# Before the first attention of a two-block layer: group 1's head norms directly behind group 0's, groups 2 and 3 behind the stream's begin with a root on VectorE alone, head tiles in four banks

## The chip, the cores and the metric

One Trainium2 chip, one core of it. The metric is the device time of one execution in microseconds. The kernel is one launch, written by hand for each engine: TensorE (PE) multiplies and transposes, VectorE (DVE) and ScalarE (ACT) compute, GpSimd (POOL) does a few copies, SyncE (SP) issues the DMAs. Every engine works through its own list in order, and the lists meet in semaphores. Runs of the kernel before lie between 849.14 and 851.42 us.

## The reference

Two layers on x of 2 batches x 1024 tokens x 128 features. Only the first layer's attention and feed-forward bear on the change.

```python
# layer 0, on xn = layernorm(x)
h = layernorm(xn) * ln_w + ln_b
q, k, v = heads(h @ qkv_w.T + qkv_b)          # 16 heads of 8 features
q = q / max(norm(q), 1e-12);  k = k / max(norm(k), 1e-12)
attn = softmax(q @ k.T * sqrt(8));  out = attn @ v
x1 = x + xn + out @ out_w.T + out_b
# the feed-forward, every operand in blocks of 16 rounded to FP4 values times a scale
g = fp4(xn) @ fp4(w_gate).T;  u = fp4(xn) @ fp4(w_up).T
x1 = x1 + fp4(silu(g) * u) @ fp4(w_down).T
# layer 1: attention linear in the tokens, then 160 experts (top 8) and a shared one, on layernorm(x1)
```

## The kernel before

The 2048 tokens are 16 tiles of 128, four tiles to a group: groups 0 and 1 are the first batch, groups 2 and 3 the second. (In the kernel's and the change's words "batch 1's second group" is group 1, and "batch 2" is groups 2 and 3.)

*Ahead of the attention.* Layer norms, transposes `h_T` (L1128) and projections `qkv` (L1136) run group by group. ScalarE's `heads` (L415) copies q and k of a tile out of PSUM and squares them. VectorE's `square_sums` (L716) adds the squares of a group into `ss`, ScalarE's `head_roots` (L435) takes the square root, and VectorE's `split_heads` (L722) makes the inverse root (`inverse_root`, L648: a reciprocal and one Newton step), scales q and k with it and halves each into two f16 parts (tile HL). `head_rows` (L734) lays one tile's parts out in Q4 and K4. TensorE transposes a tile into a PSUM bank (`heads_T`, L1149: banks 6 and 7 in turn), and ScalarE or VectorE copies it into KT and QT (`head_T`, L439 and L744; even tiles ScalarE, odd tiles VectorE). Four tiles pass like this before the attention begins.

*The attention as a stream.* Scores come in units of 512 columns, three units to a trio, 171 trios. `scores(g)` (L1166) computes trio g on TensorE into three of the banks 0 to 5 once exponential g - 2 is done; `exponential(g)` (L448) takes it on ScalarE into the tile E. `values(st)` (L1182) multiplies four units of E with VS into bank 6; eight `values` steps, 8m to 8m + 7, make output m, and `output(m)` (L767), a copy on VectorE of bank 6 into the tile OS, must be done before `values(8m + 8)` begins. Where a `values` step stands is set by `after(st)` (L251): step 8 behind the scores of trio 14, steps 16 and 17 of trio 25, steps 24 and 25 of trio 36, step 32 of trio 46.

*What fills the rest of TensorE.* Bank 7 is shared by everything else, one filling at a time, behind the scores and values of the trio named in `SHADE_AT` (L259 to L269): head tiles 4 to 7 ("h"), the inputs' transposes ("x", into HT), the weights' ("w"; 2 is the down weights, into dnT), batch 2's keys and queries ("k", "q"), gate and up products ("g", "u"), and an output's transpose ("o"). TensorE waits for the bank to have been read by VectorE, which has one instruction for each filling, in the same order. If a filling stands at trio g, its reader cannot run before TensorE has come to trio g.

*VectorE's order* is written out (L836 to L964). In the stream it holds, besides the readers of bank 7: `split_heads` and `head_rows` of groups 1, 2 and 3 (`second_heads`, L831), the rounding to FP4 of weights and inputs (`quantise_down` L799, `quantise_gate_up` L805, `quantise_x` L810, each ten operations that use the tiles qy and qe, where the squares lie as well), the outputs (`output`) and their divisions (`divide`, L756), and the hidden layer of the feed-forward.

The order of TensorE ahead of the stream is at L1285 to L1308, that of ScalarE at L460 to L482. The functions that the diff touches, with their callers:

## Time and profile before

| | |
|---|---|
| runs (us) | 849.14, 850.41, 851.42; median 850.41 |
| span of the profiled execution, first to last instruction | 848.8 us |
| the profiled execution's own time | given by its span alone; the median of the runs is 1.6 us above it |
| busy: PE, DVE, ACT | 800.9 (94%), 710.2 (84%), 691.4 (81%) us |
| first to last exponential of the stream | 38.70 to 293.4 us |
| mean granted TensorE clock | 0.986 |

```profile
PE   5688999999999899899999999999999999999997
...
DVE  7879676366568858859999999999999999999997
ACT  4779898999999756558888888888888888888885
...
PEclk9989999999999999899999999999999999999999
```

These four rows of the profile's page cut the span into 40 slices of 21.2 us; a digit is the busy share of a slice in tenths, and PEclk the granted TensorE clock in tenths of full speed (2.4 GHz). Slices 2 to 14 are the attention's stream; from slice 19 on the experts run, with every engine near full. Busy matmuls include waits inside TensorE's pipeline, so a 9 is no sign that nothing is to be had. In the timelines below a row is a run of like instructions: start, length in us, engine, line, operation, output and inputs with shapes, how many, and in brackets how long the engine stood before and what ended that.

### The profile page before, as it was taken

The numbers are of one execution on the slowest core, as the hardware profiler recorded it, in microseconds if no ns is written. First come the engines' busy times: TensorE is split into PE (matmuls) and PEld (weight loads), VectorE is DVE, ScalarE is ACT, GpSimd is POOL, SyncE is SP. The second block draws the span as 40 slices with busy tenths as digits, with TensorE's granted clock in tenths as the row PEclk, the third lists the DMA queues.
The fourth block names the chain that finished last, engine by engine and source line by source line (L and its number), as shares of the span: only waits on it lengthen the run. The fifth ranks groups of instructions, "written<-read, shape, count | busy, mean of one in ns | idle before, by whom it ended". The sixth has DMA issues, their size and how long they took to land.

```text
span 848.8 us, 15935 instructions
## 1 busy us (share of the span) xinstructions
PE 800.9 (94%) x4516; PEld 518.2 (61%) x4516; DVE 710.2 (84%) x1531; ACT 691.4 (81%) x1157; POOL 31.7 (4%) x41
## 2 busy tenths in 40 slices
PE   5688999999999899899999999999999999999997
PEld 3422222222222298758888888888888888888885
DVE  7879676366568858859999999999999999999997
ACT  4779898999999756558888888888888888888885
POOL 1700000000000003100000000000000000000000
PEclk9989999999999999899999999999999999999999
DMA  4000000000000000058878788788888888888883
GB/s 126 1 1 1 1 2 1 1 1 1 2 1 1 1 1 14 28 144 215 202 203 208 201 202 208 200 203 208 200 202 210 199 203 207 201 204 207 200 202 93
DMA packets 66777, 99.89 MB, mean 118 GB/s; under 512 B 29270, under 2 KB 45942, under 8 KB 66742
## 3 DMA queue, kind: packets, MB, share of 16 engines
q1 hardware_dynamic: 66742, 99.44, 47.8%
q8 instruction: 20, 0.33, 0.2%
q14 instruction: 15, 0.12, 0.0%
HBM read 97.04 MB, written 2.36 MB: 117 GB/s over the span
## 4 chain that ended last, share of the span: by engine, by line
PE 72%; DVE 13%; ACT 8%; issue 4%; DVEq 2%; DMA 0%; ACTq 0%
PE PS L1520 9%; PE PS L1522 9%; PE PS L1513 9%; PE PS L1514 9%; PE PS L1515 9%; PE PS L1521 9%; ACT E L453 7%; PE PS L1192 6%; PE PS L1178 2%; PE PS L1241 2%; PE PS L1144 2%; PE PS L1492 1%; PE PS L1495 1%; PE PS L1329 1%; PE PS L1146 1%
## 5 line engine op out<-in xcount | busy, mean ns | idle before, releaser
L593 ACT ACTIVATE SI<-PS 128x512 f32<-128x512 f32 x320 | 191.7, 599 | 79.2 <-PE PS L1515 78.8
L453 ACT ACTIVATE E<-PS 128x1536 f32<-128x1536 f32 x171 | 233.8, 1521 | 15.5 <-PE PS L1178 15.1
L1080 DVE TENSOR_TENSOR HM<-SI,CWB 128x512 f32<-128x512 f32 x320 | 221.5, 692 | 18.5 <-ACT SI L593 0.7
L1085 DVE TENSOR_TENSOR HLo<-HM,HH 128x512 fp32r<-128x512 f32 x320 | 218.8, 684 | 0.1
L400 ACT ACTIVATE HH<-HM 128x512 fp32r<-128x512 f32 x320 | 199.5, 623 | 0.3 <-DVE HM L1080 0.2
L1192 PE MATMUL PS<-E,VS 128*32 128x512 f32 x1024 | 137.9, 620 | 2.5 <-ACT E L453 1.3
L1513 PE MATMUL PS<-XH,wgH 128*128 128x512 f32 x320 | 133.1, 416 | 0.0
L1520 PE MATMUL PS<-HH,wdH 128*128 128x512 f32 x320 | 128.1, 400 | 0.9 <-DVE HLo L1085 0.9
L1522 PE MATMUL PS<-HH,wdL 128*128 128x512 f32 x320 | 126.4, 395 | 0.0
L1515 PE MATMUL PS<-XH,wgL 128*128 128x512 f32 x320 | 126.3, 395 | 0.0
L1514 PE MATMUL PS<-XL,wgH 128*128 128x512 f32 x320 | 126.2, 394 | 0.0
L1521 PE MATMUL PS<-HLo,wdH 128*128 128x512 f32 x320 | 125.0, 391 | 0.0
L1178 PEld LDWEIGHTS PS<-QT,KT 32*128 32x128 f16 x512 | 16.5, 91 | 114.3 <-ACT E L453 95.8
L1178 PE MATMUL PS<-QT,KT 32*128 32x512 f16 x512 | 67.2, 390 | 11.9 <-ACT E L453 10.5
L1520 PEld LDWEIGHTS PS<-HH,wdH 128*128 128x128 f32 x320 | 60.2, 188 | 16.2 <-DVE HLo L1085 2.4
L1522 PEld LDWEIGHTS PS<-HH,wdL 128*128 128x128 f32 x320 | 60.0, 188 | 15.3
L1515 PEld LDWEIGHTS PS<-XH,wgL 128*128 128x128 f32 x320 | 60.1, 188 | 14.2
L1521 PEld LDWEIGHTS PS<-HLo,wdH 128*128 128x128 f32 x320 | 60.3, 188 | 13.7
L1514 PEld LDWEIGHTS PS<-XL,wgH 128*128 128x128 f32 x320 | 60.5, 189 | 10.8
L1513 PEld LDWEIGHTS PS<-XH,wgH 128*128 128x128 f32 x320 | 60.1, 188 | 11.0 <-ACT SI L593 0.6
L1192 PEld LDWEIGHTS PS<-E,VS 128*32 128x32 f32 x1024 | 21.8, 109 | 37.9 <-issue 36.3
L1070 DVE TENSOR_TENSOR wgL<-PS,wgH 128x128 fp32r<-128x128 f32 x80 | 22.6, 283 | 8.6 <-ACT wdH L400 4.6
(231 smaller groups left out, 848.3 us busy)
## 6 DMA issues: line engine op xcount, KB each, us to landing
CWB<-combine_weights SPq DMA_DIRECT2D x320, 256.0 KB, 4.0
wg_raw<-in_L_ffn_w_gate_dram SPq DMA_DIRECT2D x80, 64.0 KB, 4.0
wd_raw<-in_L_ffn_w_down_dram SPq DMA_DIRECT2D x80, 64.0 KB, 3.7
X<-in_L_attn_x_dram SPq DMA_DIRECT2D x4, 256.0 KB, 4.0
combine_weights<-CWT SPq DMA_DIRECT2D x2, 512.0 KB, 2.9
out_dram<-X SPq DMA_DIRECT2D x4, 256.0 KB, 2.9
combine_weights<-CWT SPq DMA_DIRECT2D x2, 128.0 KB, 3.7
qkvw_raw<-in_L_attn_qkv_w_dram SPq DMA_DIRECT2D x1, 192.0 KB, 3.3
```

The lines of the kernel that those rows point to most:

```text
L400: return nc.scalar.activation(dst, src, ACT.Copy)
L453: nc.scalar.activation(E[:, g % RING, 0:w, :], PS[:, 3 * (g % 2):3 * (g % 2) + w, :], ACT.Exp, scale=SCALE0).then_inc(S["exp_act"], 1)
L593: nc.scalar.activation(SI[:, slot % 2, :], bank(4 + slot % 2), ACT.Silu).then_inc(S["s_act"], 1)
L1080: TT(HM[:, slot % 4, :], SI[:, slot % 2, :], CWB[:, q, half, CH * c:CH * c + CH], ALU.mult)\
L1085: TT(HLo[:, slot % 4, :], HM[:, slot % 4, :], HH[:, slot % 4, :].bitcast(F32), ALU.subtract)\
L1192: last = MM(PS[32 * c:32 * c + 32, 6, :], VS[:, s, k, c, :], E[:, u // 3 % RING, u % 3, :], start=(k == 0), stop=(k == NB - 1), skip_group ...
L1513: MM(o, wgH[:, q, :], XH[:, c], start=True, stop=False)
L1514: MM(o, wgH[:, q, :], XL[:, c], start=False, stop=False)
L1515: MM(o, wgL[:, q, :], XH[:, c], start=False, stop=True).then_inc(S["g_pe"], 1)
L1520: MM(o, wdH[:, q, :], HH[:, s, :], start=False, stop=False, skip_group_check=True)
L1521: MM(o, wdH[:, q, :], HLo[:, s, :], start=False, stop=False, skip_group_check=True)
L1522: MM(o, wdL[:, q, :], HH[:, s, :], start=False, stop=stop, skip_group_check=True)\
```

## The change

`split_heads` becomes `scale_heads` and `halve_heads`. Group 1's norm, scaling and halving move ahead of the stream, where the square sums of groups 2 and 3 stood; those two move behind the reading of head tiles 4 to 7 and ahead of `quantise_down`. For groups 2 and 3 the inverse root is made by VectorE alone, from a seed by integer shift and three Newton steps, and ScalarE's two square roots for them go. Head tiles 0 to 3 go through banks 6, 7, 2 and 3, TensorE's waits for the copies between them go, and the projections of group 3 are spread among the transposes. Of the four "h" fillings two stand a trio later and one a trio earlier; the twelve from x(0) to w(1) stand 2 to 7 trios later; from trio 54 the table is unchanged. `output(2)` and `output(3)` move up in VectorE's list.

```diff
@@ -41,6 +41,7 @@
     BLK = 16
     GRID_MAX = 6.0
     MAGIC = 1.5 * 2.0 ** 22
+    ROOT_SEED = 0x5F3759DF
     TIE_DOWN = 1.0 - 2.0 ** -22
 
     H1, HD1 = 4, 32
@@ -228,6 +229,7 @@
         def one(a, j, form):
             return a[bass.ds(j, 1)].rearrange(form)
 
+        HEAD_BANK = (6, 7, 2, 3)
         AHEAD = 4
         STEPS = 2 * NC
 
@@ -256,9 +258,9 @@
 
 
 
-        SHADE_AT = {1: ("h", 4), 2: ("h", 5), 5: ("h", 6), 7: ("h", 7), 18: ("x", 0), 23: ("w", 2), 26: ("o", 0),
-                    30: ("k", 0), 34: ("o", 1), 35: ("x", 1), 40: ("q", 0), 42: ("w", 0), 43: ("k", 1), 45: ("g", 0),
-                    46: ("g", 1), 50: ("w", 1), 54: ("o", 2), 56: ("u", 0), 58: ("g", 2), 60: ("o", 3), 61: ("q", 1),
+        SHADE_AT = {2: ("h", 4), 3: ("h", 5), 5: ("h", 6), 6: ("h", 7), 22: ("x", 0), 30: ("w", 2), 33: ("o", 0),
+                    37: ("k", 0), 40: ("o", 1), 41: ("x", 1), 45: ("q", 0), 46: ("w", 0), 47: ("k", 1), 48: ("g", 0),
+                    50: ("g", 1), 52: ("w", 1), 54: ("o", 2), 56: ("u", 0), 58: ("g", 2), 60: ("o", 3), 61: ("q", 1),
                     63: ("u", 1), 64: ("g", 3), 65: ("o", 4), 67: ("u", 2), 70: ("g", 4), 72: ("u", 3), 74: ("g", 5),
                     75: ("k", 2), 76: ("u", 4), 78: ("u", 5), 80: ("o", 5), 82: ("x", 2), 83: ("g", 6), 84: ("o", 6),
                     86: ("g", 7), 90: ("u", 6), 94: ("k", 3), 96: ("q", 2), 99: ("q", 3), 102: ("g", 8), 103: ("u", 7),
@@ -439,7 +441,7 @@
             def head_T(t):
                 k = t % NB
                 act.wait_ge(S["qkT_pe"], t + 1)
-                src = bank(6 + t % 2).bitcast(F16).rearrange("p (w n t) -> p w n t", w=2, n=NHG)
+                src = bank(HEAD_BANK[t]).bitcast(F16).rearrange("p (w n t) -> p w n t", w=2, n=NHG)
                 copy(KT[:, :, P * k:P * k + P], src[:, 1, :, :])
                 copy(QT[:, :, P * k:P * k + P], src[:, 0, :, :]).then_inc(S["qkT_act"], 1)
 
@@ -471,11 +473,10 @@
             h_T(3)
             heads(2)
             head_roots(1)
-            heads(3)
-            head_roots(2)
-            for t in by_act_tiles(0, GT):
-                head_T(t)
-            head_roots(3)
+            heads(3, (0, 1))
+            head_T(0)
+            heads(3, (2, 3))
+            head_T(2)
             for g in range(TRIOS):
                 exponential(g)
                 if g in TANH_AT:
@@ -719,12 +720,32 @@
                 dve.drain()
                 nc.vector.tensor_scalar_max(ss[:, g, :], ss[:, g, :], 1e-24).then_inc(S["ss_dve"], 1)
 
-            def split_heads(g):
-                dve.wait_ge(S["rt_act"], g + 1)
+            def inverse_root_seeded(dst, square, tmp):
+
+                TS(dst.bitcast(I32), square.bitcast(I32), 1, None, ALU.logical_shift_right)
+                dve.drain()
+                TS(dst.bitcast(I32), dst.bitcast(I32), -1, ROOT_SEED, ALU.mult, ALU.add)
+                dve.drain()
+                for _ in range(3):
+                    TT(tmp, dst, dst, ALU.mult)
+                    dve.drain()
+                    STT(tmp, tmp, -0.5, square, ALU.mult, ALU.mult)
+                    dve.drain()
+                    STT(dst, tmp, 1.5, dst, ALU.add, ALU.mult)
+                    dve.drain()
+
+            def scale_heads(g):
                 qk = QK[g]
-                inverse_root(rn[:, g % 2, :], rt[:, g, :], ss[:, g, :], rw[:, :])
+                if g < NG // 2:
+                    dve.wait_ge(S["rt_act"], g + 1)
+                    inverse_root(rn[:, g % 2, :], rt[:, g, :], ss[:, g, :], rw[:, :])
+                else:
+                    inverse_root_seeded(rn[:, g % 2, :], ss[:, g, :], rw[:, :])
                 TT(qk, qk, rn[:, g % 2, :].unsqueeze(2).broadcast_to([P, GT * 32, HD0]), ALU.mult)
                 dve.drain()
+
+            def halve_heads(g):
+                qk = QK[g]
                 hl = HL[:, g % 2, :, :, :, :, :].rearrange("p t w h s d -> p (t w h) s d")
                 nc.vector.tensor_copy(hl[:, :, 0, :], qk)
                 dve.drain()
@@ -744,7 +765,7 @@
             def head_T(t):
                 k = t % NB
                 dve.wait_ge(S["qkT_pe"], t + 1)
-                src = bank(6 + t % 2).bitcast(F16).rearrange("p (w n t) -> p w n t", w=2, n=NHG)
+                src = bank(HEAD_BANK[t]).bitcast(F16).rearrange("p (w n t) -> p w n t", w=2, n=NHG)
                 nc.vector.tensor_copy(KT[:, :, P * k:P * k + P], src[:, 1, :, :])
                 nc.vector.tensor_copy(QT[:, :, P * k:P * k + P], src[:, 0, :, :]).then_inc(S["qkT_dve"], 1)
 
@@ -829,18 +850,22 @@
                 TT(X[:, :, :], X[:, :, :], outb[:, :].unsqueeze(1).broadcast_to([P, NT, D]), ALU.add)
 
             def second_heads(g):
-                split_heads(g)
+                scale_heads(g)
+                halve_heads(g)
                 for j in range(GT):
                     head_rows(GT * g + j)
 
             square_sums(0)
-            split_heads(0)
+            scale_heads(0)
+            halve_heads(0)
+            head_rows(0)
+            head_rows(1)
             square_sums(1)
-            for t in range(GT):
-                head_rows(t)
-            square_sums(2)
+            head_rows(2)
+            head_rows(3)
+            scale_heads(1)
             head_T(1)
-            square_sums(3)
+            halve_heads(1)
             head_T(3)
 
             def first_heads(t):
@@ -848,16 +873,17 @@
                 nc.vector.tensor_copy(KT[:, :, P * t:P * t + P], src[:, 1, :, :])
                 nc.vector.tensor_copy(QT[:, :, P * t:P * t + P], src[:, 0, :, :]).then_inc(S["shade_dve"], 1)
 
-            split_heads(1)
             head_rows(4)
             head_rows(5)
+            first_heads(4)
             head_rows(6)
+            first_heads(5)
             head_rows(7)
-            first_heads(4)
-            first_heads(5)
-            quantise_down()
             first_heads(6)
             first_heads(7)
+            square_sums(2)
+            square_sums(3)
+            quantise_down()
             quantise_x(0)
             output(0)
             second_heads(2)
@@ -868,15 +894,15 @@
             quantise_gate_up(0)
             divide(0)
             quantise_x(1)
+            output(2)
             second_keys(0)
-            output(2)
             divide(1)
             inputs_T(1)
             quantise_gate_up(1)
             second_queries(0)
+            output(3)
             gate_up_weights(0)
             second_keys(1)
-            output(3)
             gate_out(0)
             gate_out(1)
             quantise_x(2)
@@ -1133,9 +1159,9 @@
                     last = TR(bank(2 + g % 2)[:, P * j:P * j + P], Hn[:, GT * g + j, :], ident[:, :])
                 last.then_inc(S["hT_pe"], 1)
 
-            def qkv(g):
+            def qkv(g, tiles=range(GT)):
                 pe.wait_ge(S["hT_act"], g + 1)
-                for j in range(GT):
+                for j in tiles:
                     t = GT * g + j
 
                     if t >= 2:
@@ -1149,12 +1175,7 @@
             def heads_T(t):
                 g, j = t // GT, t % GT
                 pe.wait_ge(S["k4_dve"], t + 1)
-
-                if t >= 2 and t % 2 == 0:
-                    pe.wait_ge(S["qkT_act"], by_act(t - 1))
-                elif t >= 2:
-                    pe.wait_ge(S["qkT_dve"], by_dve(t - 1))
-                dst = bank(6 + t % 2).bitcast(F16)
+                dst = bank(HEAD_BANK[t]).bitcast(F16)
                 for n in range(NHG):
                     hs = slice(HG * n, HG * n + HG)
                     q = Q4[:, g % 2, j, hs, :, :].rearrange("p c s d -> p (c s d)")
@@ -1299,9 +1320,13 @@
             h_T(2)
             h_T(3)
             qkv(2)
-            qkv(3)
-            for t in range(GT):
-                heads_T(t)
+            qkv(3, (0, 1))
+            heads_T(0)
+            heads_T(1)
+            qkv(3, (2,))
+            heads_T(2)
+            qkv(3, (3,))
+            heads_T(3)
             pe.wait_ge(S["w2T_act"], 1)
             pe.wait_ge(S["qkT_act"], by_act(GT))
             pe.wait_ge(S["qkT_dve"], by_dve(GT))
```

## Rows read from the trace of the kernel before

**Rows 1.** Timeline of ScalarE in the stream (columns as told above): the exponentials.

```profile
38.70 2.79 ACT L453 ACTIVATE E<-PS 128x1536 f32<-128x1536 f32 x2
45.36 1.45 ACT L453 ACTIVATE E<-PS 128x1536 f32<-128x1536 f32 x1 [3.87 <-PE PS L1178]
...
53.21 26.97 ACT L453 ACTIVATE E<-PS 128x1536 f32<-128x1536 f32 x20 [0.49 <-PE PS L1178]
81.50 14.92 ACT L453 ACTIVATE E<-PS 128x1536 f32<-128x1536 f32 x11 [1.32 <-PE PS L1178]
98.62 13.54 ACT L453 ACTIVATE E<-PS 128x1536 f32<-128x1536 f32 x10 [2.19 <-PE PS L1178]
...
114.14 13.74 ACT L453 ACTIVATE E<-PS 128x1536 f32<-128x1536 f32 x10
```

**Rows 2.** Timeline of TensorE in the stream: fills and values behind waits.

```profile
43.74 0.29 PE L1281 MATMUL PS<-ident,Q 128*128 128x128 f16 x1 [5.56 <-DVE K L741]
...
68.47 0.66 PE L1237 MATMUL PS<-ident,Hn 128*128 128x128 f32 x4
...
79.15 1.92 PE L1192 MATMUL PS<-E,VS 128*32 128x512 f32 x16 [1.20 <-DVE OS L770]
...
94.81 3.38 PE L1192 MATMUL PS<-E,VS 128*32 128x512 f32 x16
...
125.14 0.86 PE L1241 MATMUL PS<-guT,HT 128*128 128x352 f32 x2 [1.04 <-DVE AO L764]
```

**Rows 3.** Timeline of VectorE: square sums, then group 1's root, rows and first copy.

```profile
27.09 1.22 DVE L718 TENSOR_REDUCE ss<-qe 128x128 f32<-128x1024 f32 x1
...
37.23 0.94 DVE L650 RECIPROCAL rn<-rt 128x128 f32<-128x128 f32 x1
...
43.12 0.29 DVE L737 COPY Q<-HL 128x512 f16<-128x512 f16 x1
...
45.02 0.41 DVE L848 COPY KT<-PS 128x512 f16<-128x512 f16 x1
```

**Rows 4.** Timeline of VectorE in the stream: first rows of its larger items.

```profile
47.56 0.51 DVE L677 TENSOR_REDUCE qs<-dn_raw 128x22 f32<-128x352 f32 x1
...
51.66 0.52 DVE L697 TENSOR_TENSOR dn_raw<-qy,qs 128x352 f32<-128x352 f32 x1
...
55.57 0.68 DVE L677 TENSOR_REDUCE qs<-XN 128x32 f32<-128x512 f32 x1
...
61.55 0.69 DVE L770 COPY OS<-PS 128x512 f32<-128x512 f32 x1 [0.28 <-PE PS L1192]
62.16 0.94 DVE L650 RECIPROCAL rn<-rt 128x128 f32<-128x128 f32 x1
...
70.44 0.94 DVE L650 RECIPROCAL rn<-rt 128x128 f32<-128x128 f32 x1
...
78.33 0.68 DVE L770 COPY OS<-PS 128x512 f32<-128x512 f32 x1
...
85.27 0.26 DVE L759 RECIPROCAL rden<-PS 128x16 f32<-128x16 f32 x1
...
85.81 0.68 DVE L677 TENSOR_REDUCE qs<-XN 128x32 f32<-128x512 f32 x1
```

**Rows 5.** Windows: length, busy us of PE, PEld, DVE, ACT, POOL, then PEclk, DMA.

```profile
40.00:42.00 2.00, 0.00 (x0) 0.00 (x0) 1.85 (x3) 1.49 (x2) 0.00 (x0) 0.50 0.00 0
...
78.00:80.00 2.00, 0.85 (x8) 0.34 (x12) 2.00 (x6) 2.00 (x2) 0.00 (x0) 1.00 0.00 0
```

**Rows 6.** Timeline of VectorE: the inverse root's inner operations, and the scaling.

```profile
63.54 0.29 DVE L654 TENSOR_TENSOR rw<-rw,ss 128x128 f32<-128x128 f32 x1
63.91 0.23 DVE L656 TENSOR_SCALAR rw<-rw 128x128 f32<-128x128 f32 x1
...
64.57 1.23 DVE L726 TENSOR_TENSOR QK<-QK,rn 128x1024 f32<-128x1024 f32 x1
```

**Rows 7.** Groups by line and form, 0 to 130 us: busy us, mean ns, idle before.

```profile
L693 DVE SCALAR_TENSOR_TENSOR qy<-qe,qy 128x352 f32<-128x352 f32 x2 | 1.1, 525 | 0.2
```

## The prediction

> **What bounds the kernel now.** Read ScalarE's timeline first: the change touches the stream of 171 exponentials (trios 0 to 170) of the first attention and what leads up to it. The reader is to see the pitch and the gaps [rows 1]. Trios 6 to 25 run 20 in 26.97 us, 1.348 us each; trio 0 starts at 38.70, trio 6 at 53.21, where the pitch alone gives 38.70 + 6 x 1.348 = 46.79. The start loses 6.4 us. Two more gaps stand before trios 26 (81.50) and 37 (98.62); from there to trio 57 (114.14 + 9 x 1.374 = 126.5) there is no large one. ScalarE's pitch is the bound wherever TensorE delivers scores in time.
>
> TensorE's timeline says why it doesn't [rows 2]. At 43.74 it has waited 5.56 us for VectorE's rows of tile 4; at 79.15 for `output(1)`, VectorE's copy of bank 6, without which `values(16)` may not begin. TensorE works in order, so all later scores stand behind either wait. VectorE's timeline shows the other side [rows 3, 4]: `output(0)` at 61.55 had waited 0.28 us for its data, and `output(1)` ran at 78.33, just ahead of TensorE's going on. VectorE's order and the stream are level there.
>
> The windows give the clock [rows 5]: 0.50 (1.2 GHz) in 40 to 42, after TensorE had stopped; 1.00 (2.4 GHz) in 78 to 80 in spite of the wait of 1.20 us. At 2.4 GHz two `values` steps (x16) take 1.92 us; those at 94.81, at the lower level, 3.38 [rows 2].
>
> **Part by part.** No moved step issues a DMA, and none passes SP's or GpSimd's queue; all of it is VectorE's order, and what TensorE and ScalarE find in it.
>
> *Before the stream.* The square sums and split of group 0 are unchanged and end at 27.09 [rows 3]. Then: four tiles' rows at (45.02 - 43.12) / 4 = 0.48 us, 1.9; `square_sums(1)` 1.22 + 0.23 = 1.45 (its second operation as the 128x128 one in [rows 6]); group 1's scaling and halving, 43.12 - 37.23 = 5.9; two tile copies of two instructions, 2 x 0.8. That is 37.9, where scaling now only starts at 37.23: group 1 fits into VectorE's waits for banks and the place of square sums 2 and 3. Four banks free TensorE of its waits for copies, but the last copy is now VectorE's. Trio 0 starts at about 38.8; I count no gain, and half a microsecond to either side. The two roots that leave ScalarE lay beside VectorE's longer chain to trio 0: nothing, and some tenths if ScalarE were last.
>
> *First trios.* Group 1's scaling no longer lies behind trio 1, so the wait of 5.56 us goes. Late next are the fills of bank 7 for tiles 4 to 7, now behind trios 2, 3, 5 and 6. The last needs exponential 4 done, 38.8 + 5 x 1.348 = 45.5; with its scores, fill and copy VectorE is free at 47 at the earliest. If the clock falls as at 40 to 42 (TensorE has nothing between the last head tile and trio 0), three trios with `values` and a fill take 2.5 to 3 us instead of 1.35, and it is 51. I take 50. Trio 8 then starts at 50 to 52, now at 53.21 + 2 x 1.348 = 55.9: so far 4 to 6 us are gained.
>
> *VectorE's order after that.* `square_sums(2)` and `(3)` have moved behind these copies: 2 x 1.45 = 2.9. `quantise_down` takes 51.66 + 0.52 - 47.56 = 4.6, `quantise_x(0)` 61.55 - 0.28 - 55.57 = 5.7 [rows 4], and only then comes `output(0)`, 62.16 - 61.55 = 0.6. 50 + 13.2 + 0.6 = 63.8. `values(8)` needs it in trio 14, which comes at about 50.5 + 6 x 1.348, some 58.5. **First hold**, 5 us. Restarts with two `values` steps are in the rows: 81.50 - 79.15 = 2.35 us to the next exponential warm, 98.62 - 94.81 = 3.81 cold; with one step (1.92 / 2 or 3.38 / 2 less) 1.4 or 2.1. So trio 15 starts at 65.9, now at 53.21 + 9 x 1.348 = 65.3. The gain is spent.
>
> *Seeded roots.* Groups 2 and 3 lose a chain of 64.57 - 62.16 = 2.41 us [rows 4, 6] and get 9 two-tensor operations 63.91 - 63.54 = 0.37 apart and 2 scalar ones (64.57 - 63.91 - 0.37 = 0.3 apart): 3.9. Each group is 1.5 us longer. A scalar_tensor_tensor of 128x128 has no row: between the tensor_scalar's 0.23 and the 0.525 of a 128x352 one [rows 7], six of them move a group by -0.4 to +1.4; I take the 0.29 of the tensor_tensor of that size.
>
> *Fill of x(0), from trio 18 to 22.* Second heads 2 end at 63.8 + (70.44 - 62.16 - 0.6) + 1.5 = 73.0 (0.6 for the copy between). The fill ends 1.1 us after the exponential before it starts (68.47 + 0.66 [rows 2] against 53.21 + 11 x 1.348 = 68.0). From trio 15 at 65.9, 6 x 1.348 and 1 us for trios still cold make it 76.1: VectorE waits 3 us. Then the copy 0.6, second heads 3 (78.33 - 70.44 + 1.5 = 9.4), `output(1)` 0.6: 86.7, now 78.9. **Second hold**, `values(16)` in trio 25; trio 26 at 86.7 + 3.8 = 90.5, now 81.50.
>
> *Fill of the down weights, from trio 23 to 30.* VectorE's next instruction after `output(1)` reads it, and nothing may pass. Trio 29 at 90.5 + 3 x 1.348, plus 1.1: VectorE stands from 86.7 to 95.6. Then down weights and gate/up weights 85.27 - 78.33 - 0.6 = 6.3, `divide(0)` 85.81 - 85.27 = 0.55, `quantise_x(1)` 5.7, `output(2)` 0.6: 108.8. **Third hold**, `values(24)` in trio 36; trio 37 at 108.8 + 3.8 = 112.6, now 98.62: +14.
>
> *Later fills.* x(1) moves from trio 35 to 41: 112.6 + 3 x 1.348 + 3 (the keys' fill, a `values` step, x's fill) = 119.6; 0.6 + 5.7 + 0.6 + 0.6 end `output(3)` at 127.1, due in trio 46 at 124.6; trio 47 starts near 129.7, now some 112.4 (98.62 + 13.54 and a tanh): +17. The gate fill of tile 1 moves from 46 to 50. VectorE's work behind it (two `quantise_x`, a weight copy, a division, 12.5 us) stays, and the up fill in trio 56, which needs that division, waits 1.04 us for it already [rows 2]. Trio 50 at 135, the tile's copy at 135.6, the division at 148, trio 57 at 148.7 against 126.5. **Sum: +22 us.** From the fill of trio 54 on the positions are the old ones and ScalarE's pitch binds, so nothing is given back: the attention's end and all behind it shift. The profiled span of 848.8 becomes 871. The median of the runs (850.41) is 1.6 above that span: 872.
>
> *The clock* decides much of it. Each hold stops TensorE for 2 to 7 us; after 5.56 us of waiting the rows show 0.50 soon, after 1.20 us still 1.00 [rows 2, 5], and the holds lie nearer the first. The Trainium skill (TensorE: Matmul & The Clock Gate, HAM oscillation) says that a matmul stream which keeps stopping for its input falls to half rate and pays the warm-up again at every stop. By that rule the sum is 872. With every restart as at 79.15, and 47 for the first heads, the stations are 13.8 to `output(0)`, 1.4 + 6 x 1.348 + 1.1 = 10.6 to x(0), 10.6 to `output(1)`, 2.35 + 3 x 1.348 + 1.1 = 7.5 to the down weights, 13.2 to `output(2)`, 9.2 to x(1), 7.5 to `output(3)`, 7 to the gate copy and 13.5 to trio 57: 92.9, so 139.9, +13.4, 864. With 51 and two more trios cold at each hold it is +27, 877.
>
> **The rivals.** *Lateness only*: VectorE is late by the work put into it, 2.9 + 2 x 1.5 = 5.9 us, but the later fills don't starve it, and the stream follows at +6: 856. For it: in the rows VectorE's copies after 79 are soon followed by work. Against: its order is fixed, and the fill in trio 30 lies five pitches behind the trio that waits for `output(1)`.
>
> *The gain stays*, the other side: VectorE reaches `output(0)` before trio 14 asks for it, and of the 4 to 6 us 5 are kept: 845. The place is the copy at 61.55, and it decides at 58.5: with 13.8 us to its end, the last copy of the first heads must end by 44.7. Against: its fill can't be written before 45.5.
>
> *Gain and holds cancel*: the first fills are done at 47, one hold of 5 us takes the gain back, the later ones vanish: 850. *The seed's chain costs no more than the old one*, the change's price missing: 3 us less, 869, inside my range.
>
> **How the numbers follow.** Forecast 0.76, its own range 863 to 878; lateness only 0.12; gain stays 0.07; cancel 0.05. The runs spread from 849.14 to 851.42, so 0.3%, 2.6 us, is what can be told from no change. Faster 0.07, same 0.05, slower 0.88. With the bounds of the unknown operation above, and down to the lateness case, 857 to 881.
>
> **What would show it.** On TensorE, waits of some 5 us for the copy into OS ahead of three `values` steps, with the clock at 0.50 behind them. On VectorE, idle time ahead of the copies into HT and dnT, released by TensorE. On ScalarE, gaps at trios 15, 26 and 37, none of 3.9 us at trio 2, and trio 57 near 149. The forecast is wrong if `output(0)` is copied before 59, or if nothing is idle ahead of dnT.

## The result

Four runs of the changed kernel lie between 881.71 and 884.09 us, median 883.7, against 850.37 for the kernel before beside it: a ratio of 1.0391 (95% interval 1.0373 to 1.0409), 33 us slower, where 22 were forecast. The profiled span is 881.7 us (848.8 before).

| | before | after |
|---|---|---|
| busy PE, DVE, ACT (us) | 800.9, 710.2, 691.4 | 810.9, 712.6, 691.4 |
| mean granted TensorE clock | 0.986 | 0.967 |
| last exponential ends | 293.4 | 324.0 |

No engine has noticeably more work (VectorE 2.4 us, TensorE 10 at the lower clock); the 33 us are idle time. The page's slices (21.2 us before, 22.0 here) show where:

```profile
DVE  7777445545756884885999999999999999999997
ACT  4866666799999975656888888888888888888886
...
PEclk9888888899999998999999999999999999999999
```

ScalarE, at 8 and 9 in slices 4 to 13 before, has 6s in slices 3 to 7 and is back at 9 from slice 9 on; VectorE falls to 4 and 5 in slices 5 to 10; PEclk is 8 in slices 2 to 8, and once more in 16, behind the stream (before, in slices 3 and 17). The timeline of ScalarE's exponentials in the changed kernel, to be set beside [rows 1]:

```profile
38.30 5.48 ACT L455 ACTIVATE E<-PS 128x1536 f32<-128x1536 f32 x4 [1.06 <-PE PS L1199]
...
67.15 1.45 ACT L455 ACTIVATE E<-PS 128x1536 f32<-128x1536 f32 x1 [6.20 <-PE PS L1199]
69.52 13.54 ACT L455 ACTIVATE E<-PS 128x1536 f32<-128x1536 f32 x10 [0.92 <-PE PS L1199]
92.50 14.88 ACT L455 ACTIVATE E<-PS 128x1536 f32<-128x1536 f32 x11 [9.44 <-PE PS L1199]
115.39 1.45 ACT L455 ACTIVATE E<-PS 128x1536 f32<-128x1536 f32 x1 [8.01 <-PE PS L1199]
118.14 5.48 ACT L455 ACTIVATE E<-PS 128x1536 f32<-128x1536 f32 x4 [1.29 <-PE PS L1199]
...
134.79 1.45 ACT L455 ACTIVATE E<-PS 128x1536 f32<-128x1536 f32 x1 [4.02 <-PE PS L1199]
137.96 1.45 ACT L455 ACTIVATE E<-PS 128x1536 f32<-128x1536 f32 x1 [1.72 <-PE PS L1199]
...
157.41 1.45 ACT L455 ACTIVATE E<-PS 128x1536 f32<-128x1536 f32 x1 [4.63 <-PE PS L1199]
```

Each of its long gaps (4 us and more) stands behind a wait of TensorE for VectorE. TensorE's timeline in the changed kernel ([rows 2]):

```profile
64.57 1.93 PE L1213 MATMUL PS<-E,VS 128*32 128x512 f32 x8 [5.86 <-DVE OS L791]
...
88.21 3.64 PE L1213 MATMUL PS<-E,VS 128*32 128x512 f32 x16 [7.39 <-DVE OS L791]
...
111.10 3.64 PE L1213 MATMUL PS<-E,VS 128*32 128x512 f32 x16 [5.96 <-DVE OS L791]
...
155.22 1.54 PE L1262 MATMUL PS<-guT,HT 128*128 128x352 f32 x2 [4.02 <-DVE AO L785]
```

and VectorE's, in which the waits run the other way ([rows 4]):

```profile
63.83 0.69 DVE L791 COPY OS<-PS 128x512 f32<-128x512 f32 x1
64.43 0.22 DVE L725 TENSOR_SCALAR rn<-ss 128x128 int32<-128x128 int32 x1
...
68.33 1.23 DVE L744 TENSOR_TENSOR QK<-QK,rn 128x1024 f32<-128x1024 f32 x1
...
77.42 0.69 DVE L807 COPY HT<-PS 128x512 f32<-128x512 f32 x1 [3.74 <-PE PS L1258]
...
87.38 0.68 DVE L791 COPY OS<-PS 128x512 f32<-128x512 f32 x1
97.69 0.69 DVE L804 COPY dnT<-PS 88x512 f32<-88x512 f32 x1 [9.63 <-PE PS L1251]
...
117.74 0.69 DVE L794 COPY KT<-PS 128x1024 f16<-128x1024 f16 x1 [6.69 <-PE PS L1237]
```

Read the last two in turn. 64.57: TensorE has waited 5.86 us for `output(0)`. 77.42: VectorE has waited 3.74 us for the fill of x(0). 88.21: TensorE 7.39 for `output(1)`. 97.69: VectorE 9.63 for the fill of the down weights. 111.10: TensorE 5.96 for `output(2)`. 117.74: VectorE 6.69 for k(0). The two engines stand in turn, each for the other. The delay against the kernel before is +1.8 us at trio 15, +11.0 at trio 26, +16.8 at 37, +22.4 at 47, +30.9 at 57. From there on it stays at 30 to 32, and with the feed-forward behind the stream it comes to 32.9.

### The profile page after: what moved, and what is told of

It reads as the page before. It is cut to its first block, busy times and chain, and to the rows that moved or that the text cites. A ratio compares the mean times of both kernels' runs of the same rounds, so it can differ in the third digit from the quotient of the medians.

```text
span 881.7 us, 15957 instructions
## 1 busy us (share of the span) xinstructions
PE 810.9 (92%) x4516; PEld 520.7 (59%) x4516; DVE 712.6 (81%) x1543; ACT 691.4 (78%) x1155; POOL 33.7 (4%) x41
## 4 chain that ended last, share of the span: by engine, by line
PE 72%; DVE 16%; ACT 6%; issue 3%; DVEq 2%; DMA 0%; ACTq 0%
PE PS L1545 9%; PE PS L1547 8%; PE PS L1538 8%; PE PS L1539 8%; PE PS L1540 8%; PE PS L1546 8%; PE PS L1213 8%; ACT E L455 5%; PE PS L1199 3%; PE PS L1262 2%; PE PS L1354 1%; PE PS L1517 1%; PE PS L1520 1%; DVE qy L696 1%; DVE qy L686 1%
## 5 line engine op out<-in xcount | busy, mean ns | idle before, releaser
L455 ACT ACTIVATE E<-PS 128x1536 f32<-128x1536 f32 x171 | 234.5, 1510 | 47.7 <-PE PS L1199 47.3
L1213 PE MATMUL PS<-E,VS 128*32 128x512 f32 x1024 | 144.7, 647 | 23.4 <-DVE OS L791 22.1
L1547 PE MATMUL PS<-HH,wdL 128*128 128x512 f32 x320 | 126.4, 395 | 0.0
L1262 PE MATMUL PS<-guT,HT 128*128 128x352 f32 x64 | 28.2, 523 | 4.4 <-DVE AO L785 4.2
```

The costliest lines, as they stand in the source:

```text
L455: nc.scalar.activation(E[:, g % RING, 0:w, :], PS[:, 3 * (g % 2):3 * (g % 2) + w, :], ACT.Exp, scale=SCALE0).then_inc(S["exp_act"], 1)
L1213: last = MM(PS[32 * c:32 * c + 32, 6, :], VS[:, s, k, c, :], E[:, u // 3 % RING, u % 3, :], start=(k == 0), stop=(k == NB - 1), skip_group ...
L1547: MM(o, wdL[:, q, :], HH[:, s, :], start=False, stop=stop, skip_group_check=True)\
```

## The experiments

Stations of the profiled executions, us (trio starts inside a run of exponentials are worked out with its mean pitch):

| kernel | median | trio 0 | trio 15 | trio 26 | trio 37 | last exponential ends |
|---|---|---|---|---|---|---|
| before | 850.4 | 38.7 | 65.3 | 81.5 | 98.6 | 293.4 |
| after | 883.7 | 38.3 | 67.2 | 92.5 | 115.4 | 324.0 |
| before, new fills | 878.1 | 38.2 | 64.6 | 87.1 | 110.0 | 317.6 |
| after, old fills | 855.1 | 37.8 | 66.2 | 87.6 | 102.5 | 296.5 |
| after, two fills back | 875.6 | 37.7 | 66.0 | 87.3 | 108.7 | 315.2 |
| after, three fills back | 870.0 | 38.2 | 67.0 | 88.5 | 103.6 | 310.1 |
| after, clock kept up | 876.3 | 37.8 | 65.3 | 87.7 | 108.6 | 316.1 |
| old fills, sums into gaps | 852.1 | 37.8 | 63.5 | 84.9 | 99.8 | 294.7 |
| before, another order | 844.3 | 38.2 | 60.8 | 75.7 | 90.7 | 287.2 |

**The fills put back.** "Fills" in the table stands for the twelve places x(0) to w(1) and those of `output(2)` and `output(3)`.

```diff
-  22: ("x", 0), 30: ("w", 2), 33: ("o", 0), 37: ("k", 0), 40: ("o", 1), 41: ("x", 1),
-  45: ("q", 0), 46: ("w", 0), 47: ("k", 1), 48: ("g", 0), 50: ("g", 1), 52: ("w", 1),
+  18: ("x", 0), 23: ("w", 2), 26: ("o", 0), 30: ("k", 0), 34: ("o", 1), 35: ("x", 1),
+  40: ("q", 0), 42: ("w", 0), 43: ("k", 1), 45: ("g", 0), 46: ("g", 1), 50: ("w", 1),
...
+  second_keys(0)
   output(2)
-  second_keys(0)
...
   second_queries(0)
-  output(3)
   gate_up_weights(0)
   second_keys(1)
+  output(3)
```

> The changed kernel with the places of the twelve bank-7 fills x(0) to w(1) (trios 18, 23, 26, 30, 34, 35, 40, 42, 43, 45, 46, 50) and of output(2) and output(3) on VectorE put back; the head prelude, the norms inside the stream and the four head banks stay. In the changed kernel's trace trio 15 starts at 67.15 against 65.35 before (+1.8), trio 26 at 92.50 against 81.50 (+11.0), trio 37 at 115.39 against 98.62 (+16.8), trio 47 at 134.79 against 112.40 (+22.4), trio 57 at 157.41 against about 126.5 (+30.9). Theory (VectorE waits for fills that TensorE may issue only behind trios which wait for VectorE: 3.74 for x(0), 9.63 for w(2), 6.69 for k(0)): the hold before trio 15 stays (start 66 to 68), x(0) and w(2) are then there when VectorE comes, output(1) is copied 3.7 earlier, trio 26 starts near 88.7 (+7), output(2) no longer holds trio 37 (+4 to +6), and the end comes 24 to 28 us before the changed kernel's: 858 us (854 to 864). Rival (the work that was put on VectorE ahead of the outputs is late by itself, wherever the fills stand): the delay still grows past trio 37, 872 to 884 us.

855.1 us (ratio 1.0063, 1.0039 to 1.0087): inside the theory's range, and 28.6 of the 33 us are gone. In this kernel VectorE has no idle time ahead of x(0) or the down weights. ScalarE's timeline of this kernel:

```profile
66.24 1.45 ACT L455 ACTIVATE E<-PS 128x1536 f32<-128x1536 f32 x1 [6.21 <-PE PS L1199]
...
87.59 28.47 ACT L455 ACTIVATE E<-PS 128x1536 f32<-128x1536 f32 x21 [5.71 <-PE PS L1199]
```

Trios 26 to 46 run in one row, where the changed kernel has gaps of 8.01, 1.29 and 0.34.

**The other corner: the kernel before with the new fills.** The diff above turned round, in the kernel before:

```diff
-  18: ("x", 0), 23: ("w", 2), 26: ("o", 0), 30: ("k", 0), 34: ("o", 1), 35: ("x", 1),
+  22: ("x", 0), 30: ("w", 2), 33: ("o", 0), 37: ("k", 0), 40: ("o", 1), 41: ("x", 1),
...
```

> The kernel before, its prelude, norms and two head banks untouched, with the changed kernel's places of the twelve fills x(0) to w(1) and of output(2) and output(3). With the runs of 850.4 (old prelude, old fills), 883.7 (new, new) and 855.1 (new prelude, old fills) this is the fourth corner. Theory (the fills make the loss by themselves): trio 22 starts near 74.8 in the kernel before, so x(0), read there at 69.84, is waited for some 5.6 us, output(1) is copied at 84 instead of 78.33, trio 26 starts near 88 instead of 81.50, w(2) behind trio 30 is waited for some 9 us more, trio 37 starts near 111, and the rest goes as in the changed kernel: 877 us (870 to 882). Rival (the fills are only late because the new prelude and the roots in the stream made VectorE late, and cost little without them): 852 to 862 us.

878.1 us (1.0308 to 1.0342). VectorE's timeline of this kernel, then ScalarE's:

```profile
73.80 0.69 DVE L786 COPY HT<-PS 128x512 f32<-128x512 f32 x1 [4.61 <-PE PS L1237]
...
92.27 0.69 DVE L783 COPY dnT<-PS 88x512 f32<-88x512 f32 x1 [9.35 <-PE PS L1230]
...
111.70 0.69 DVE L773 COPY KT<-PS 128x1024 f16<-128x1024 f16 x1 [6.07 <-PE PS L1216]
```

```profile
87.08 14.88 ACT L453 ACTIVATE E<-PS 128x1536 f32<-128x1536 f32 x11 [7.63 <-PE PS L1178]
109.98 1.45 ACT L453 ACTIVATE E<-PS 128x1536 f32<-128x1536 f32 x1 [8.02 <-PE PS L1178]
```

The same waits as in the changed kernel (4.61, 9.35 and 6.07 us), with none of its other edits. So the four corners are 850.4; 855.1 with the new prelude alone; 878.1 with the new fills alone; 883.7 with both. The fills cost 27.7, the rest 4.7, and the sum, 32.4, is within a microsecond of the 33.3 of both together. The new fill places make the loss by themselves, also where nothing else has made VectorE late. They were always moved back or forth together with the two outputs in this comparison, so what the outputs' places cost alone is not shown.

**Two fills back, then three.**

```diff
-  22: ("x", 0), 30: ("w", 2), 33: ("o", 0),
+  18: ("x", 0), 23: ("w", 2), 33: ("o", 0),
...
```

> The changed kernel with two fills alone moved back: x(0) from trio 22 to 18 and w(2) from trio 30 to 23. Theory (mutual waiting): the waits of 3.74 in front of the copy of x(0) and of 9.63 in front of dnT go, output(1) is copied near 83.6 instead of 87.38, trio 26 starts near 88.8, output(2) is ready near 97 and trio 37 starts without a hold on it near 103.5 instead of 115.39: 12 us gained there; what follows hangs on trios 37 to 50 as before and keeps its own 14 us: 872 us (868 to 876). Rival (only VectorE's added work counts): 880 to 885 us, as VectorE's idle time returns in front of the next copy. Second rival (all the later holds follow from the first two): 858 to 864 us.

875.6 us, at the upper end of the theory's range, but by another way than it said: trio 37 started at 108.71, not 103.5. VectorE's timeline of this kernel says why:

```profile
97.57 0.26 DVE L780 RECIPROCAL rden<-PS 128x16 f32<-128x16 f32 x1 [8.50 <-PE PS L1227]
...
103.89 0.69 DVE L791 COPY OS<-PS 128x512 f32<-128x512 f32 x1
```

Neither x(0) nor the down weights are waited for now, but VectorE came to `divide(0)` some 8.5 us before o(0), which still stood behind trio 33. With o(0) at 26 as well:

```diff
-  33: ("o", 0),
+  26: ("o", 0),
```

> The changed kernel with three fills alone moved back: x(0) to trio 18, w(2) to 23 and o(0) to 26. In the run with two of them (875.57 us) VectorE's wait of 9.63 for w(2) came back as one of 8.50 for o(0), which stood behind trio 33. Theory (each wait of VectorE for a fill is handed on to the next fill that stands behind trios not yet run): the 8.50 goes, output(2) is copied near 97 instead of 103.89 and trio 37 starts near 105 instead of 108.71, but k(0) behind trio 37 is then waited for some 9 us instead of 5.61, which gives part of it back to the later outputs: 871.5 us (869 to 874). Rival (the third fill frees the whole hold of 6.49 before trio 37 and nothing takes its place): 867 to 869.

```profile
98.23 0.69 DVE L791 COPY OS<-PS 128x512 f32<-128x512 f32 x1 [1.72 <-PE PS L1213]
104.96 0.69 DVE L794 COPY KT<-PS 128x1024 f16<-128x1024 f16 x1 [6.04 <-PE PS L1237]
```

870.0 us (1.0213 to 1.0247). `output(2)` is copied at 98.23 and the hold before trio 37 has gone, a little more than I expected; k(0) is then waited for 6.04 us, where I had about 9. A wait for a fill is handed on to the next fill that stands too late. The gain of the first two came to 8 us and that of the third to 5.6, not to the length of the waits removed.

**The clock kept up in the holds.**

```diff
+  KEEP = {14: 40, 25: 50, 36: 40}      # behind the scores of these trios
...
+      pe.wait_ge(S["shade_dve"], at)   # until bank 7 has been read
+      for j in range(KEEP[g]):
+          TR(bank(7)[:, P * (j % GT):P * (j % GT) + P], ident[:, :], ident[:, :])
```

> The changed kernel with idle transposes on TensorE (40, 50 and 40 of them, 128x128, into bank 7) behind the scores of trios 14, 25 and 36, in the time in which TensorE waits for output(0), output(1) and output(2) and in which its granted clock falls to 0.50. Nothing else changes. Theory (part of the missed 11 us is the half rate after each hold): with the clock kept at 1.00 the 8 and 16 values matmuls that follow take about 1.07 and 1.95 instead of 1.93, 3.64 and 3.64 us, and the starvation of 0.92 before trio 16 and 1.29 before trio 38 goes: about 1.9 + 1.8 + 3.0 us, and 877 us (874 to 881). Rival (VectorE alone sets when trios go on, and the restarts are hidden in its next wait): 881 to 886 us. If the idle transposes run at the half rate themselves they end behind the copy that TensorE waits for, and the time rises, up to 888.

876.3 us (1.0292 to 1.0326): 7.4 us less, with more work on TensorE and nothing moved. (Of the 7.9 us between the two profiled executions 0.8 is there at trio 8, ahead of the first idle transpose.) TensorE's timeline of this kernel, and the windows of the same stretch here and in the changed kernel (the length, then busy us of PE, PEld, DVE, ACT and POOL, then PEclk):

```profile
57.86 4.59 PE L1288 MATMUL PS<-ident 128*128 128x128 f32 x40
63.81 1.07 PE L1213 MATMUL PS<-E,VS 128*32 128x512 f32 x8 [1.36 <-DVE OS L791]
```

```profile
64.00:66.00 2.00, 2.00 (x19) 0.25 (x11) 1.63 (x6) 0.69 (x1) 0.00 (x0) 1.00 0.00 0
```

```profile
64.00:66.00 2.00, 1.43 (x8) 0.20 (x8) 1.70 (x6) 0.00 (x0) 0.00 (x0) 0.50 0.00 0
90.00:93.00 3.00, 3.00 (x22) 0.45 (x18) 0.00 (x0) 0.50 (x1) 0.00 (x0) 0.50 0.00 0
```

40 idle transposes take 4.59 us, and after a further 1.36 us of waiting PEclk is still 1.00: the eight `values` matmuls take 1.07 us, not the 1.93 of 64.57 above. In the changed kernel the clock was 0.50 there and, behind the next hold, up to 93. The Trainium skill (TensorE: Matmul & The Clock Gate, HAM oscillation) says that a stream of matmuls that keeps stopping for its input, there a DMA, pays the warm-up at each stop. The trace agrees, with VectorE in the DMA's place: three stops cost some 7 us by this run.

**Kept up in the kernel with the old fills**, twice, and both missed.

```diff
+  KEEP = {14: 40, 25: 40}
```

> The kernel with the fills and outputs put back (the run of 855.12 us), and with 40 idle transposes on TensorE behind the scores of trio 14 and 40 behind those of trio 25, where its trace still has holds of 6.21 and 5.71 us. Theory (holds and half rate add up, and what the fills left is these two holds): trio 15's values at the full rate give back 0.9 and the 0.65 before trio 16, the 16 values behind output(1) 1.7: trio 26 near 86.7 instead of 87.59 and the last exponential 2 us earlier, 853 us (850 to 855). Rival (VectorE's chain to output(1), which has no idle time from 48.78 to 82.48, is all that counts, and the clock only inside it): output(1) is copied at 82.5 again and only the second restart's 1.7 shows, of which the later slack takes the most: 854 to 856.

860.4 us, 5 slower than without. TensorE's timeline of this kernel:

```profile
84.34 6.88 PE L1288 MATMUL PS<-ident 128*128 128x128 f32 x40 [6.06 <-DVE dnT L804]
```

The bank into which the transposes go held the down weights, whose reader stands behind `output(1)`: they waited 6.06 us for it and ran after the hold. The second try:

```diff
-  23: ("w", 2), 26: ("o", 0),
+  27: ("w", 2), 28: ("o", 0),
...
-  KEEP = {14: 40, 25: 40}
+  KEEP = {14: 40, 25: 36}
```

> The run of 860.37 us mended: there the idle transposes behind trio 25 stood behind the copy of w(2) out of bank 7, which follows output(1), so they began after the hold and cost 6.88 us. Here w(2) and o(0) are filled behind trios 27 and 28 instead of 23 and 26, so bank 7 is free, and the transposes (40 and 36) stand inside the two holds. Theory: trio 26 near 86.5 instead of 87.59, 853 us (850.5 to 855.5). Rival (the later slack takes it, or w(2) behind trio 27 is now waited for): 855 to 858.

859.7 us. Trio 26 did start at 86.34, as expected, but the late down weights gave VectorE a wait of 4.21 us, and o(0)'s reader, `divide(0)`, came late in its turn. k(0), behind trio 30, needs the bank that it frees: TensorE waited 3.52 us, and the stream stood before trio 31.

```profile
88.05 0.69 DVE L804 COPY dnT<-PS 88x512 f32<-88x512 f32 x1 [4.21 <-PE PS L1251]
```

```profile
95.08 0.62 PE L1237 MATMUL PS<-ident,K 128*128 128x128 f16 x8 [3.52 <-DVE AO L785]
```

So four trios on one fill and two on another cost more than two cold restarts gave, which is the change's own lesson in small. Whether the restarts alone would pay in this kernel stays open.

**The seeded root.**

```diff
-  for _ in range(3):
+  for _ in range(1):
```

> The changed kernel with one Newton step instead of three in the seeded root of groups 2 and 3 (the norms are less exact). Two steps of three operations leave each of the two roots, about 2.1 of its 3.90 us. Theory: group 2's root stands before VectorE's wait of 3.74 for x(0), which takes its gain back; group 3's stands between that wait and output(1), so trio 26 starts about 2.1 earlier, near 90.4, the wait for w(2) moves with it and the end comes 2 us earlier: 881.5 us (880 to 883). Rival (every microsecond of VectorE's added work counts): 4.2 us earlier, 879.5.

One run, 879.9, which by the time alone is the rival's 879.5. The trace decides. VectorE's timeline of this kernel:

```profile
76.16 0.69 DVE L807 COPY HT<-PS 128x512 f32<-128x512 f32 x1 [5.62 <-PE PS L1258]
...
83.92 0.68 DVE L791 COPY OS<-PS 128x512 f32<-128x512 f32 x1
```

The first root's gain went for the most part into the next wait, which grew from 3.74 to 5.62 us: from `output(0)` to the copy of x(0) it is 13.3 us here and 13.6 in the changed kernel. From there to `output(1)` it is 7.76 and 9.96, and these 2.2 us went through. Of the other 1.6 of the 3.8, the edit can have no part in 0.9: trio 15, ahead of any seeded root, starts at 66.21 here and at 67.15 in the changed kernel. The rest is made up of differences of 0.2 to 0.4 us in the stretches behind a restart (trio 16, for one, starts 0.60 late and not 0.92). So one root counted, as the theory had it. That one execution differs so much from the next is my reading of the 1.6, and with one run it is not tested.

**What the new prelude itself does.** In the kernel with the old fills, the sums of groups 2 and 3 put back ahead of the stream:

```diff
   halve_heads(1)
+  square_sums(2)
+  square_sums(3)
   head_T(3)
...
-  square_sums(2)
-  square_sums(3)
   quantise_down()
```

> The kernel with the fills and outputs put back, and with the squares' sums of groups 2 and 3 (two sums of about 1.4 us on VectorE) back ahead of the first exponential; the seeded roots stay inside the stream. Theory (VectorE works from the prelude to output(1) without idle time but for the head tiles' fills, so the place of a piece of work in this chain changes nothing, and an earlier begin of the stream is given back in the hold before trio 15): the first exponential starts 2 to 3 us later, the hold before trio 15 shrinks by as much, trios 15 and 26 start within 1 us of 66.2 and 87.6: 855 us (853 to 858). Rival (the stream's begin is worth its microseconds): 857.5 to 859.

856.4 us (1.0046 to 1.0090). ScalarE's timeline of this kernel:

```profile
41.11 5.48 ACT L455 ACTIVATE E<-PS 128x1536 f32<-128x1536 f32 x4 [4.13 <-PE PS L1199]
...
66.48 1.45 ACT L455 ACTIVATE E<-PS 128x1536 f32<-128x1536 f32 x1 [2.68 <-PE PS L1199]
```

Trio 0 starts 3.3 us later than without this edit, trio 15 within 0.3 of it (66.48 and 66.24). The stream's begin is worth nothing that these runs can tell, since the hold before trio 15 takes it back. The remaining 4.7 us may come from VectorE's idle time ahead of the copies of head tiles 4 to 7: 3.1 us in the kernel before, 7.6 with the new prelude and the old fills. The next kernel puts the sums there:

```diff
   head_rows(5)
+  square_sums(2)
   first_heads(4)
   head_rows(6)
+  square_sums(3)
   first_heads(5)
...
-  square_sums(2)
-  square_sums(3)
```

> The kernel with the fills and outputs put back (855.12 us), and with the squares' sums of groups 2 and 3 moved from behind the copy of head tile 7 into VectorE's idle time in front of the copies of head tiles 4 and 5 (2.89 and 2.01 us there in its trace). It asks where that kernel's remaining 4.7 us against the kernel before come from. Theory (group 1's 5.9 us of scaling and halving left the stream, but VectorE then stands 2.89 + 2.01 + 1.97 + 0.71 = 7.6 us for the fills of tiles 4 to 7 where it stood 1.13 + 0.63 + 1.33 = 3.1, so the freed time is lost there): the two sums of 1.4 us cost nothing in those waits, output(0) is copied near 60.0 instead of 62.91, trio 15 starts near 63.4 instead of 66.24, output(1) is copied near 79.6 and trio 26 starts near 84.7 instead of 87.59; the end comes 1 to 3 us earlier, as the stream takes part of it back by trio 60: 853 us (851 to 854.5). Rival (the copies of tiles 6 and 7 come later by what is put ahead of them): output(0) stays within 1 us of 62.9, and 854.5 to 857.

852.1 us (1.0013 to 1.0037; twelve runs from 850.13 to 854.55). VectorE's timeline of this kernel:

```profile
40.96 0.42 DVE L873 COPY KT<-PS 128x512 f16<-128x512 f16 x1 [1.46 <-PE PS L1303]
...
60.22 0.69 DVE L791 COPY OS<-PS 128x512 f32<-128x512 f32 x1
...
79.78 0.69 DVE L791 COPY OS<-PS 128x512 f32<-128x512 f32 x1
```

VectorE waits 1.46 us ahead of head tile 4's copy, where it waited 2.89 without the sums. `output(0)` at 60.22, trio 15 at 63.45, `output(1)` at 79.78 and trio 26 at 84.90 are each within 0.3 us of what was expected. So 3 of the prelude's 4.7 us are time that it freed on VectorE and then spent waiting. The other 1.7, within what these runs can tell, I don't assign.

**Another order.** The kernel before with its own prelude, and VectorE's list and the fills rearranged: batch 2's roots, halves and rows, wanted by the scores only in the stream's second half, behind the first outputs.

```diff
   output(0)
-  second_heads(2)
+  scale_heads(2)
   inputs_T(0)
-  second_heads(3)
+  quantise_down()
+  halve_heads(2)
   output(1)
-  down_weights()
+  head_rows(8)
+  divide(0)
   quantise_gate_up(0)
...
-  18: ("x", 0), 23: ("w", 2), 26: ("o", 0), 30: ("k", 0), 34: ("o", 1), 35: ("x", 1),
+  17: ("x", 0), 24: ("o", 0), 28: ("o", 1), 34: ("w", 0), 35: ("x", 1), 42: ("g", 0),
```

> The kernel before, its head prelude and roots unchanged, with another order of VectorE's work inside the stream and other places of the fills: second roots, halves and rows of batch 2 (wanted by the scores only from trio 86 on) spread behind output(0) to output(5), the fill of w(2) from trio 23 to 78, k(0) from 30 to 71, each fill placed where its input is ready and its reader due. Theory (what stops the stream in the first 60 trios is that outputs stand behind work that is not yet due): before's ScalarE has idle time of 3.87, 0.64, 0.96, 0.49, 1.32 and 2.19 us and more up to trio 100 within 254.7 us for 171 exponentials of 1.35; half of it, 9 us, goes: 841 us (836 to 847). Rival (VectorE's work in the stream is the bound in any order): 848 to 852.

844.3 us, ratio 0.9923 (0.9906 to 0.9939): faster than both kernels. ScalarE's timeline, and its waits over the stream (total us, times, longest):

```profile
47.17 53.04 ACT L453 ACTIVATE E<-PS 128x1536 f32<-128x1536 f32 x39 [0.63 <-PE PS L1194]
```

```profile
ACT E L453 <- PE PS L1194: 8.4, 17, 1.4
```

The same view of the changed kernel reads 47.3 us, 24 times, 9.4 at the longest; of the kernel before 15.1, 16 and 3.9. With the changed kernel's prelude, seeded roots and banks, and an order made in the same way (the sums and group 2's root stand between the copies of the head tiles there):

```diff
+  output(0)
   quantise_x(0)
-  output(0)
-  second_heads(2)
-  inputs_T(0)
-  second_heads(3)
+  quantise_gate_up(0)
   output(1)
+  quantise_x(1)
+  halve_heads(2)
+  head_rows(8)
...
```

> The changed kernel's prelude, four banks and seeded roots with an order and fills made in the same manner for them: output(0) directly behind down's quantisation, output(1) ahead of the second x quantisation, halves and rows of batch 2 behind output(1) to output(4). Theory: no hold of more than 2 us is left before trio 60, so the stream runs from 37.8 with stops only of the head tiles: 845 us (840 to 851); it comes out some 3 to 6 us above the kernel before with such an order, as its two roots of 3.90 and its sums of 1.4 stand inside the stream. Rival (seeded roots and sums in the stream cost more than any order gives): 852 to 860.

```profile
47.84 54.32 ACT L455 ACTIVATE E<-PS 128x1536 f32<-128x1536 f32 x40 [1.67 <-PE PS L1210]
```

849.7 us (0.9977 to 0.9997), at the upper end of the theory's range: an order and fills that suit it give the changed prelude 34 us back, no more than the level of the kernel before. Against the other prelude with an order of the same kind it is 5.4 us behind. Its trio 57 starts 7.3 us ahead of that of the kernel before (119.1 and 126.4), and its last exponential ends at 293.5, level with it: what it gains in the first third of the stream it loses behind. Why, no run asks.

## Why the prediction was right, and where it wasn't

The chain of causes held. Each station against the trace, in us:

| station | forecast | measured |
|---|---|---|
| trio 0 starts | 38.8 | 38.30 |
| first heads done | 50 | 50.4 |
| `output(0)` done | 63.8 | 64.43 |
| trio 15 starts | 65.9 | 67.15 |
| x(0) read | 76.1 | 77.42 |
| `output(1)` done | 86.7 | 88.0 |
| trio 26 starts | 90.5 | 92.50 |
| down weights read | 95.6 | 97.69 |
| trio 37 starts | 112.6 | 115.39 |
| trio 47 starts | 129.7 | 134.79 |
| gate copy of tile 1 | 135.6 | 142.10 |
| trio 57 starts | 148.7 | 157.41 |

Every hold and every starved copy named there is in the trace, behind the trio named. The seeded root, a term bounded from both sides, took 68.33 - 64.43 = 3.90 us, as forecast, with 0.29 for the operation that had no row.

The time, 883.7, lies above the range of 857 to 881. **The step that failed is the price of a restart at 1.2 GHz**: too small at the first three holds, and left out in most places behind them:

- To the first exponential behind a hold it took 2.1 us with one `values` step and 3.81 with two; the trace has 67.15 - 64.43 = 2.7, 92.50 - 88.0 = 4.5 and 115.39 - 111.0 = 4.4. The row at 94.81 [rows 2], from which the price came, has 3.38 us for sixteen matmuls, and it isn't all at the lower level: the kernel before shows PEclk 0.69 in 94 to 95, 0.50 from 95 to 97 and 0.61 in 97 to 98. Here the sixteen take 3.64. The price was also counted from the first matmul; the 0.1 to 0.2 us from the copy's end to it are not in the forecast. Together that is 1.9 of the 2.8 us missed by trio 37.
- From trio 37 to 47 it took 17.1 us, the trace 19.4: x(1) is read 8.2 us behind trio 37, not 7.0, since trio 38 still starts 1.29 late, and the restart behind `output(3)` takes 3.6, not 2.6 (a fill and the scores run at the lower level there, too).
- From trio 47 to 57 it took 19.0 us, the trace 22.6. Trios 48 and 49 start 1.72 and 0.66 late. VectorE's chain from the gate copy to the division came out nearly as forecast, but behind the division the forecast has 0.7 us to trio 57 and the trace 2.2: TensorE has waited 4.02 us for it, and the up fill at 155.22 takes 1.54 us at the lower level, not the 0.86 of [rows 2].
- Behind trio 57 it said that nothing changes. But the copy of `output(15)` is 1.2 us later against its last `values` (TensorE waits 2.12 in place of 0.91), and the feed-forward then starts at a clock of 0.50. What that clock costs another run shows: with the old fills TensorE has the same waits there and PEclk stays at 1.00, and from the last exponential to the end it takes 555.5 us, not 557.7. The delay of 30.9 us at trio 57 is 32.9 at the end.

These are 2.8, 2.3, 3.6 and 2.0: 10.7 us, the whole of what lies between the forecast span, 871, and the measured 881.7. Not all of it is restarts: of the 2.8, for one, 0.6 is there when `output(0)` is done.

The run with the clock kept up tests this term by itself. The forecast had some 4.6 us for what the lower clock costs at those three holds (2.1 - 1.4, twice 3.81 - 2.35, and 1 for trios still cold); taking the lower clock away there gave 7.4. So the price of these three was short by some 2 to 3 us, by experiment; what is said of the stretches behind trio 37, the larger part of the miss, rests on the traces alone. The forecast had named the clock as what decides much of the sum, but its upper estimate, 877, followed the same chain, with nothing for the places left out.

*Lateness only* (856) is refuted by the corner with the old prelude and the new fills: 878.1 without any work added to VectorE. Its number was nearly that of the other corner, 855.1, which is what the added work and waits cost where no fill starves VectorE. *The gain stays* falls with the hold before trio 15, and *gain and holds cancel* with those before trios 26 and 37, which did not vanish (7.39 and 5.96 us). *The seed's chain* cost what was forecast, and about half of its price, group 2's, was hidden in the wait for x(0).

## What to carry over

Where two engines work through fixed lists and wait for each other in turn, a transfer placed later on one list is paid twice: its reader stands, and what stands behind the reader on its list is late for the first engine. Sum such a chain station by station, and price every restart with the clock that the hold leaves behind, for as many steps as the trace shows it low, not only for the first. Time freed on an engine is worth only what can be put into it: here the freed time became a wait until other work was placed there.

## What the runs showed of the hardware

- Idle 128x128 transposes at 0.115 us each (4.59 / 40) held the granted clock at 1.00 through a wait that otherwise ended at 0.50, and a remaining wait of 1.36 us did not lower it. At the two levels eight `values` matmuls take 1.07 and 1.93 us, sixteen 1.92 and 3.64.
- The clock also fell without a long hold, and the same waits did not always lower it. At the stream's end of the changed kernel TensorE waited 1.30, 2.12 and 0.81 us with 20 matmuls between, and PEclk was 0.50 from 329 to 335. With the old fills it waited 1.31, 2.12 and 0.81 us with the same matmuls between, and PEclk was 1.00 throughout (299 to 311).
